# Mixing of Fourier modes in a spectral convolution: one product of 128 rows for two modes, coefficient columns filled with zeros, four column tiles in turn

**Trace summary.** How to read it: one execution, slowest core, us unless ns; L and a number is a source line. 1 busy time by engine, 2 the same in 40 slices (tenths; PEclk the granted TensorE clock), 3 DMA queues, 4 the chain that set the end, 5 groups by cost and what they waited for, 6 DMA issues and landing times. The chain is left out here.

```text
span 4660.3 us, 152910 instructions
## 1 busy us (share of the span) xinstructions
PE 3750.7 (80%) x63427; PEld 2350.2 (50%) x63427; DVE 2683.8 (58%) x4309; ACT 2206.1 (47%) x2870; POOL 1472.7 (32%) x1450
## 2 busy tenths in 40 slices
PE   6765558434999977299999999999999999990388
PEld 5665445332343322056666666666666666660133
DVE  4303646442333345467878777787877878784411
ACT  5500114232222234167777777777777777771111
POOL 0001210011000012155656565565656556550000
PEclk9955659766999988699999999999999999995699
DMA  3265659998787757312122121221212122119766
GB/s 93 67 132 143 177 116 255 232 345 201 214 225 208 217 197 267 108 54 75 51 60 66 49 83 50 72 59 51 68 55 73 55 72 60 41 50 287 216 189 176
DMA packets 804820, 606.68 MB, mean 130 GB/s; under 512 B 65992, under 2 KB 727112, under 8 KB 795756
## 3 DMA queue, kind: packets, MB, share of 16 engines
q1 hardware_dynamic: 652424, 442.79, 35.9%
q10 hardware_dynamic: 141840, 121.83, 8.4%
q0 software_dynamic: 9984, 33.56, 2.2%
HBM read 383.31 MB, written 214.70 MB: 128 GB/s over the span
## 5 line engine op out<-in xcount | busy, mean ns | idle before, releaser
L1547 DVE TENSOR_SCALAR df_t<-df_d 128x1024 f32<-128x1024 f32 x1024 | 1248.1, 1219 | 258.6 <-PE df_d L1618 255.5
L1527 ACT ACTIVATE df_t<-df_a 128x1024 f32<-128x1024 f32 x1024 | 1048.1, 1024 | 683.8 <-PE df_a L1618 683.8
L1473 POOL TENSOR_SCALAR df_t<-df_t 128x1024 f32<-128x1024 f32 x1024 | 1064.5, 1040 | 925.3 <-ACT df_t L1527 925.3
L1670 PE MATMUL df_o<-df_t,df_zs 128*32 128x128 f32 x36864 | 1220.5, 276 | 0.5 <-DVE df_u L1565 0.5
L1670 PEld LDWEIGHTS df_o<-df_t,df_zs 128*32 128x32 f32 x36864 | 945.2, 110 | 393.6 <-issue 355.6
L1651 PE MATMUL df_z<-df_wz,df_x 32*128 32x288 f32 x4096 | 774.7, 454 | 6.1 <-POOL df_x L1493 5.8
L1533 ACT ACTIVATE df_zs<-df_z 128x576 f32<-128x576 f32 x1024 | 661.2, 646 | 7.3 <-PE df_z L1651 7.3
L1618 PE MATMUL df_a<-df_ix,net_sel 7*128 7x512 bf16 (+1 forms) x2048 | 504.1, 383 | 0.6 <-DVE df_zt L1580 0.6
L1618 PE MATMUL df_d<-df_ix,net_sel 7*128 7x512 bf16 (+1 forms) x2048 | 491.1, 379 | 0.0
L1553 DVE TENSOR_SCALAR df_t<-df_s 128x512 f32<-128x512 f32 x512 | 354.1, 692 | 140.4 <-PE df_s L1618 140.4
L1651 PEld LDWEIGHTS df_z<-df_wz,df_x 32*128 32x128 f32 x4096 | 307.4, 183 | 87.6 <-ACT df_zs L1533 66.8
(11 more groups left out here) (224 smaller groups left out, 4398.9 us busy)
## 6 DMA issues: line engine op xcount, KB each, us to landing
r_x<-x SPq DMA_DIRECT2D x64, 512.0 KB, 14.2
x<-r_x ACTq DMA_DIRECT2D x64, 512.0 KB, 11.4
gc_x<-x SPq DMA_DIRECT2D x240, 128.0 KB, 5.0
dc_x<-x SPq DMA_DIRECT2D x240, 128.0 KB, 3.2
dc_xt<-x_2t SPq DMA_DIRECT2D x240, 128.0 KB, 4.6
lc_x<-x SPq DMA_DIRECT2D x112, 256.0 KB, 4.6
fw_x<-in_x SPq DMA_DIRECT2D x32, 512.0 KB, 6.7
iv_x<-in_x SPq DMA_DIRECT2D x64, 256.0 KB, 4.7
```

The lines of the kernel that those rows point to most:

```text
L1473: g.tensor_scalar(t, t, 1.0, 0.0, ALU.min, ALU.max).then_inc(clipped, 1)
L1527: act.activation(t, ps_a[:], ACT.Relu).then_inc(a_read, 1)
L1547: v.tensor_scalar(t, ps_d[:], 0.0, 1.0, ALU.max, ALU.min).then_inc(d_read, 1)
L1670: mm = pe.matmul(ps_o[32 * q:32 * q + 32, 0:P], Zs[:, n % 2, q, 32 * k:32 * k + 32], T[:, n % 2, slot(k), P * q:P * q + P], start=(start a ...
```

**Timings so far.**

- median of 3 runs: 4675.08 us (4657.65 to 4681.07)
- profiled execution: 4662.39 us, its span 4660.3 us
- busy over the span: TensorE 80%, VectorE 58%, ScalarE 47%, GpSimd 32%
- mixing stage: about 225 to 405 us of the span
- in it: TensorE busy 117.5 us, VectorE 12.1 us, GpSimd 15.1 us

**Computes.**

```python
x_ft = jnp.fft.rfft2(x)
out_lo = jnp.einsum('bixy,ioxy->boxy', x_ft[:, :, :32, :32], w1)    # w1 = w1r + 1j * w1i
out_hi = jnp.einsum('bixy,ioxy->boxy', x_ft[:, :, -32:, :32], w2)   # w2 = w2r + 1j * w2i
out_ft = zeros; out_ft[:, :, :32, :32] = out_lo; out_ft[:, :, -32:, :32] = out_hi
out = jnp.fft.irfft2(out_ft, s=(128, 128)) + bias
```

**Modification.** A product now covers all 128 partitions, that is the low and the high rows kx of one mode index at once, with 32 columns of weights. So that the two modes don't mix, `FC` has 32 columns for each mode index: on partitions 0 to 63 the coefficients stand in the first 16 and zeros in the last 16, on partitions 64 to 127 the other way round. The zeros are written once, by four memsets at the start of the stage (the buffers' zero halves are not overwritten later); GpSimd copies each chunk in two pieces of 64 partitions. A step is 64 products, and successive products go to the four column tiles (output partitions 0, 32, 64, 96) in turn. A tile `g` holds one row kx and one half of the 32 columns ky, so the layout of the results in PSUM and in `out` differs, and a step is stored by eight DMAs of 64 packets of 512 B instead of one of 128 x 2 KB; `spec` itself is laid out as before. VectorE copies a step in one instruction. Counts of semaphores follow.

```diff
--- before.py
+++ after.py
@@ -255,8 +255,8 @@
     CH = 4
     with Stage(nc, sems, "mx") as s:
         WT = s.sb("w", [P, 2, C, CH * M2])
-        FC = s.sb("fc", [P, 2, CH * M2, 2 * B])
-        out = s.sb("out", [P, 2, 2, M2, B])
+        FC = s.sb("fc", [P, 2, CH * M2, 2, 2 * B])
+        out = s.sb("out", [P, 2, 4, M2 // 2, B])
         ps = [s.ps(f"m{k}", [P, 512]) for k in range(2)]
         w_in = [s.sem(f"w_in{k}") for k in range(2)]
         passed, f_in, full, read, sent = s.sem("passed"), s.sem("f_in"), s.sem("full"), s.sem("read"), [s.sem(f"sent{k}") for k in range(2)]
@@ -279,13 +279,22 @@
 
             @block.gpsimd
             def _(g):
+                def spread(k, src):
+
+                    for h in range(2):
+                        r = slice(64 * h, 64 * h + 64)
+                        g.tensor_copy(FC[r, k, :, h, :], src[r].rearrange("p m r b -> p m (r b)")).then_inc(f_in, 1)
+
                 for k in range(2):
-                    g.tensor_copy(FC[:, k], F[:, k * CH * M2:(k + 1) * CH * M2].rearrange("p m r b -> p m (r b)")).then_inc(f_in, 1)
+                    for h in range(2):
+                        g.memset(FC[64 * h:64 * h + 64, k, :, 1 - h, :], 0.0).then_inc(f_in, 1)
+                for k in range(2):
+                    spread(k, F[:, k * CH * M2:(k + 1) * CH * M2])
                 with g.Fori(1, M1 // CH // 2) as i:
                     for k in range(2):
                         g.wait_ge(full, (2 * i + k - 1) * (CH // 2))
                         alone(g, passed)
-                        g.tensor_copy(FC[:, k], F[:, bass.ds((2 * i + k) * (CH * M2), CH * M2)].rearrange("p m r b -> p m (r b)")).then_inc(f_in, 1)
+                        spread(k, F[:, bass.ds((2 * i + k) * (CH * M2), CH * M2)])
 
             @block.tensor
             def _(pe):
@@ -293,20 +302,16 @@
                 with pe.Fori(0, M1 // CH // 2) as i:
                     for k in range(2):
                         pe.wait_ge(w_in[k], 128 * (i + 1))
-                        pe.wait_ge(f_in, 2 * i + k + 1)
+                        pe.wait_ge(f_in, 4 + 2 * (2 * i + k + 1))
                         for j in range(CH // 2):
                             n = (2 * i + k) * (CH // 2) + j
                             pe.wait_ge(read, n + 1)
                             alone(pe, passed)
-                            for par in range(2):
-                                for ky in range(M2):
-                                    m = (2 * j + par) * M2 + ky
-                                    for half in range(2):
-                                        r = slice(64 * half, 64 * half + 64)
-                                        o = 64 * par + 32 * half
-                                        mm = pe.matmul(ps[j % 2][o:o + 32, 16 * ky:16 * ky + 16], WT[r, k, :, m],
-                                                       FC[r, k, m, :], start=True, stop=True,
-                                                       tile_position=(64 * half, o))
+                            for y in range(M2 // 2):
+                                for g in range(4):
+                                    m = (2 * j + g // 2) * M2 + 16 * (g % 2) + y
+                                    mm = pe.matmul(ps[j % 2][32 * g:32 * g + 32, 32 * y:32 * y + 32], WT[:, k, :, m],
+                                                   FC[:, k, m].rearrange("p h f -> p (h f)"), start=True, stop=True)
                             mm.then_inc(full, 1)
 
             @block.vector
@@ -315,21 +320,23 @@
                     for k in range(2):
                         n = 2 * i + k
                         v.wait_ge(full, n + 1)
-                        v.wait_ge(sent[k], 16 * (i + 1))
-                        for r in range(2):
-                            ins = v.tensor_copy(out[:, k, r], ps[k][:].rearrange("p (y r b) -> p y r b", r=2, b=B)[:, :, r, :])
-                        ins.then_inc(read, 1)
+                        v.wait_ge(sent[k], 128 * (i + 1))
+                        v.tensor_copy(out[:, k], ps[k][:].rearrange("p (y x b) -> p x y b", x=4, b=B)).then_inc(read, 1)
 
             @block.scalar
             def _(a):
                 for k in range(2):
-                    a.sem_inc(sent[k], 16)
+                    a.sem_inc(sent[k], 128)
                 with a.Fori(0, NP // 2) as i:
                     for k in range(2):
                         a.wait_ge(read, 2 * i + k + 3)
-                        a.dma_start(one(spec, 2 * i + k), out[:, k].rearrange("p r y b -> p (r y b)")).then_inc(sent[k], 16)
+                        dst = one(spec, 2 * i + k).rearrange("(par hl o) (r kh f) -> par kh o hl r f", par=2, hl=2, r=2, kh=2)
+                        for g in range(4):
+                            for h in range(2):
+                                a.dma_start(dst[g // 2, g % 2, :, h],
+                                            out[32 * g:32 * g + 32, k, 2 * h:2 * h + 2].rearrange("o r y b -> o r (y b)")).then_inc(sent[k], 16)
                 for k in range(2):
-                    a.wait_ge(sent[k], 16 + 16 * (NP // 2))
+                    a.wait_ge(sent[k], 128 + 128 * (NP // 2))
 
 
 def spectral_inverse(nc, sems, x, spec, consts, bias, x1, gstat):
```

**Estimate beforehand.** TensorE's products and stops for code bound the mixing stage; with chunk 1 ending at 257.7, weights at 12.2 us a chunk, last products and tail, the inverse begins 69.0 us earlier: 4593.4, or 4606.1 on the median; forecast 4600, range 4577 to 4630.

**After the run.** Run time went down by 1.4%.

| | before | after |
|---|---|---|
| median | 4674.48 us (4657.65 to 4681.07, 4 runs) | 4604.30 us (4600.57 to 4614.52, 4 runs) |
| profiled execution | 4662.39 us | 4606.00 us |
| inverse's first load issued at | 405.28 us | 345.56 us |

Ratio 0.9864, 95% interval 0.9843 to 0.9885 (estimated over all runs; the quotient of the two medians is 0.9850). On another chip the same two kernels gave 4670.25 and 4611.31 us, ratio 0.9878 (0.9859 to 0.9897). The medians fell by 70.2 us and by 58.9 us; the stage itself, read from the traces, became 59.7 us shorter.

What follows compares the result with a forecast made beforehand.

Steps and rivals of the forecast that it cites:

- the sum: Mixing stage's terms added up: the inverse begins at 336.3 us instead of 405.3, 69.0 us earlier.
- Code: TensorE's mixing loop: a body of 512 pairs is kept after the first of four turns, so stops and jump waits go.
- The first rival: Mixing loop's code fetched anew every turn, 27.0 us a turn: inverse at 345.3, 60 us won, 4602 or 4615; chance 0.17.
- The pair's price: Weight load plus matmul in the mixing products: 28 ns a pair, so 7.2 us a chunk instead of 14.4.
- so the weight side decides, and I take 28: Mixing products: streaming share 13 ns, so the price with the same weights was taken, 28 ns a pair.
- by that 28, unless the clock rises: Lower bound on a mixing pair's price: 28 ns, as the weights loaded are still 32 columns.
- The weights: Mixing weight loads, 16.8 MB, uncovered and late next: 12.2 us a chunk, bounds 10.2 to 13.0.
- the small packets' surcharge: Mixing stores as 8192 packets of 512 B for 2048: 14.5 us of engines' time for 12.0, 0.3 us more a chunk.
- 0.46 each, gap included, by the inverse's eight loads of 64 KB: ScalarE's store issues in the mixing: 0.46 us each, 7.4 us a chunk, less than the weights' 12.2.
- long past: VectorE's wait for `sent` before its copies: the stores of two steps ago would have landed long before.
- GpSimd: Four fills and two copies at the mixing's start, 11.4 us, hidden by 1.1 us behind the first weights' 12.5.
- Slower: Column tiles don't overlap in the mixing: 107 ns a pair, stage end 463.4, 58 us lost, 4720; chance 0.04.

Runs made afterwards that it cites:

- order4: The kernel before with its loops over ky and par swapped, so 64-row products go to four column tiles in turn instead of two: 4661.32 us, ratio 0.9994.
- linear_unroll: linear with TensorE's loop body written out to 1024 pairs, two turns of four chunks: 4611.63 us in one run, the inverse at 338.0 us.
- linear: best with spec laid out anew in DRAM, so each store writes 128 adjacent rows: 4589.35 us, ratio 0.9823; again 4593.76 us, ratio 0.9839.
- after_unroll: The changed kernel with TensorE's loop body doubled to 1024 pairs, two turns: 4623.49 us in one run, the inverse at 349.6 us.
- linear_two: linear with products taking turns on two column tiles, then on the other two: the inverse at 329.8 us, 3.7 later; no total time given.
- small_packets: The changed kernel with one store DMA a step writing 512 packets of 512 B, values in another order: 4585.1 us in one run.
- one_store: The changed kernel with one store of 128 x 2 KB a step instead of eight, values in another order: 4586.1 us in one run.
- best: The changed kernel with column tiles holding a chunk's four rows kx, and two stores of 128 x 2 KB a chunk: 4611.35 us, ratio 0.9901.

**Why the prediction was right or wrong.**

- **The time**: forecast 4600, range 4577 to 4630; measured 4604.3. The stage was to begin the inverse at 336.3; it does at 345.6. So the sum was 9.3 us too kind, and that the forecast still came within 4.3 us of the median is in part luck. Scatter hid the error: the medians of the first chip lie 70 us apart, those of the second 59, and the stages' times say 60. The profiled executions lie 56 us apart: up to the last convolution the gap is 62.8 us (its first load is issued at 4380.8 and 4318.0 us), and that stage's loads were issued over 259.9 us in the kernel before and 266.5 in the changed one. That stage isn't changed, and order4, which has it as in the kernel before, took 266.7.
- **Code**, called the choice that weighs most, held: 4 packets instead of 38, no stop at jumps. order4 and linear_unroll show both sides of it. The limit lies between 648 pairs, kept in the forward transform, and 1024. The first rival, a fetch at every turn, is out, but not by the time: it gave 345.3 for the start of the inverse, and 345.6 was measured. Only the packets and the missing stops tell the two apart. Nor did the choice weigh most. The sum had 9.0 us between kept and fetched (336.3 and 345.3); linear_unroll against linear gives 11.8, but after_unroll against the changed kernel only 2.1 to 4.0. The page that spoke for the rival (the Trainium skill, "Runtime: NRT & Kernel Launch", Instruction fetch mechanics), by which no cache keeps instructions and a taken branch out of the current two pages forces a fetch, disagrees with these runs for bodies of 512 and 648 pairs. The same section gives TensorE room for 2048 instructions, which are 1024 pairs, and the limit found here agrees with that.
- **The pair's price** was mis-sized: 28 ns taken, 15.4 to 16.3 measured (3.95 us / 256, 2.09 / 128). The step that failed is "so the weight side decides, and I take 28": I took the old 28 for the price of a weight load of 32 columns. It was that of two tiles in turn (order4, linear_two); with four, the pairs of different column tiles overlap further. The lower bound "by that 28, unless the clock rises" was no bound: in the stretches of products the granted clock was 0.50, as before. The rule on row groups (the Trainium skill, "TensorE: Matmul & The Clock Gate", Part 3) disagrees with the products themselves: all share their rows, each pair's matmul lasts 245 ns, and they start some 16 apart. The same Part also lets a load run ahead into a background buffer of weights; no run here can show whether that is what happens. In the time the error cost nothing, since the products bind nothing.
- **The weights** were taken as what is late next, at 12.2 us a chunk with bounds 10.2 to 13.0. In linear, where they do bind, chunks come 10.8 to 11.0 us apart (262.56, 273.33, 284.19). Inside the bounds, and the small packets' surcharge wasn't there (small_packets). The error of 1.3 us a chunk went against the one below.
- **The stores** are the step that failed for the time: "0.46 each, gap included, by the inverse's eight loads of 64 KB". An issue of a 32 KB store takes 585 ns at least and 805 with all around it, so 12.9 us a chunk instead of 7.4, more than the weights need. The stores fall behind the products: after the last product, at 323.5, the stage runs on for 22.0 us where the sum had 6.6. Wrong with it was that VectorE's wait for the stores of two steps ago is "long past": it waited 72.5 us there. The row was of another engine's queue and another shape, and I gave the price no upper bound. With 0.8 the step's 6.4 us would have stood beside the weights' 6.1 and shown the binding one.
- **GpSimd**: four fills take 7.2 us, the coefficients of chunk 0 are ready some 11.3 us after the start, the weights after 12.9. Hidden, as put, with a margin of 1.6 us. The waits that the views put down to GpSimd later, and at the start of one_store, were for weights or for a bank, as read above.
- **Slower** (107 ns a pair, 463 us) is out by a factor of six.

**What to carry to other kernels.**

Before halving an engine's work, look at whether its busy time covers the fetch of its own code: stops after multiples of 128 pairs and packets of the instruction queue tell. What paid here was half as many pairs, and so half as much code to fetch. Products of about half the price alone, which one swap of two loops gives, brought nothing; a loop body short enough to be kept added 2 to 4 us in the changed kernel and 11.8 in linear, where less else stood in the way. And when a change multiplies DMA issues, price the issue on the engine that makes it: eight stores of 32 KB took ScalarE 6.4 us to issue and ended the stage, while with one of 256 KB a step the weights did.

**What the runs showed of the hardware that I had not expected.**

- Products that take turns on four column tiles start 15 to 20 ns apart (pairs, at 1.2 GHz for the 15 to 16), on two tiles 27 to 28, with 64 rows and 16 moving columns as with 128 rows and 32. The order of the modes goes with a difference as well: 15.4 ns where successive tiles take modes 16 apart in `WT` and `FC` (the changed kernel), 19.6 where they take modes 32 apart (linear). The clock isn't the reason: the mean granted clock was 0.50 in a chunk of the changed kernel (261.15 to 265.10) and 0.77 in one of linear's (284.20 to 289.20), the dearer one. Nor is it for the two tiles, 27 ns at a mean of 0.80 (318.90 to 325.70 in linear_two) and 28 at 0.50 in the earlier trace rows. Why the two orders of four tiles differ stays open.
- A store of four blocks of 32 rows, the blocks far apart in DRAM, slowed the loads beside it (chunks 10.3 to 16.6 us apart in best), the same bytes in adjacent rows did not (10.8 to 11.0), though a packet of 2 KB took some 90 ns in both.
- An issue of a 32 KB store on ScalarE took some 755 ns, gap included, with no load beside it (6.04 us for the eight of the last step but one).
- Packets of 512 B instead of 2 KB in these stores cost nothing that could be seen, with the loads' queue busy all the time.
